# Where the variance sum of a transformer layer is put, and when the layer's weights are loaded and split

## The chip, the cores and the metric

The kernel runs on one core of one Trainium2 chip. The metric is the device time of one execution in microseconds (us); for kernels with more than one run the median is given. One execution was profiled. A core has five engines that run their own instruction streams and meet by semaphores: TensorE (PE, with its weight loads as PEld), VectorE (DVE), ScalarE (ACT), GpSimd (POOL) and SyncE (SP, which here only issues DMAs). PSUM, into which TensorE writes, has 8 banks of 512 float32 columns on each partition.

## The reference, cut to what matters

Four blocks follow each other on 16 sequences of 512 tokens with 256 channels, each as x = x + layernorm(block(layernorm(x))): an RWKV block, a gated MLP with integer weights (GLU), a selective state space block (Mamba), and a transformer of two layers. The change lies in the last one. One of its layers:

```python
h = shift_token(x)
q, k, v = split(h @ wqkv)                   # 8 heads of 64
q, k = rotary_xpos(l2norm(q) * qs, l2norm(k) * ksc)
o = local_attention(q, k, v)                # windows of 128 tokens, each sees itself and the one before
x = x + o @ wo
h = shift_token(x)
h = (h - mean(h)) / sqrt(var(h) + 1e-05) * lg + lb
a, g = split(h @ w1 + b1)                   # 2 x 682 columns
x = x + (a * gelu(g)) @ w2 + b2
```

Here `mean` and `var` are over the 256 channels. `shift_token` moves half of the channels by one token.

## The kernel before, in words

`build` (L73) runs the stages one after the other, with a barrier of all engines between them (`next_stage`): `rwkv_stage`, `glu_stage`, `mamba_stage`, `transformer_layer` for layer 0, `transformer_layer` for layer 1. Channels lie on partitions, in two halves of 128. Products that must be precise are done three times over, with every float32 operand split into a high part (rounded by ScalarE's copy to fp32r) and a low part (the rest, by a subtraction on VectorE or GpSimd): high x high, high x low, low x high.

**The layer's start.** SP issues seven DMAs for the layer's weights and tables (L1262 to L1269): all of `tr_win` (q, k, v and W1) and `tr_wback` (Wo and W2) into the tile `work`, then the rotary tables, their gains, the parameters, the identity and the mask; then the first two sequences. ScalarE and VectorE wait for all seven. ScalarE loads its function table and writes the high parts of all 8404 weight columns in one instruction (L1515); meanwhile VectorE multiplies the rotary tables by their gains (L1660), and then it writes all low parts in one instruction (L1665), which reads the raw weights and the high parts, both in SBUF. Then everything waits for that one: ScalarE makes the high part of the first sequence (L1523), GpSimd its low part (L1799), and TensorE starts with the q and k projections (L1303).

**The ticks.** A layer then runs in ticks, 8 to a sequence (two to each window of 128 tokens). In every tick each engine goes through its part of the order once: the functions called `tick`, one for each engine, are an order written out by hand. In a tick, attention of one half window runs: scores (L1337), masked maximum on VectorE (L1675, four instructions, the first work of VectorE in most ticks), exponentials on ScalarE (L1542), their scaling on VectorE (L1760), the transposes of the probabilities on TensorE (L1348), their copy to SBUF on VectorE (L1785), and, in the next tick, the product with V (L1363). In odd ticks VectorE also turns q and k by the rotary tables (L1704, twice) and GpSimd adds the two parts (L1864); in even ticks VectorE scales them (L1737) and TensorE transposes them (L1325). The scores of a tick wait for the copy L1785 of the tick before.

The second half of a sequence, from the product with Wo to W2, starts 11 ticks after its first tick and is spread over the attention of the next sequences. Its ticks are counted as steps d = 0 to 7; `rel` is the sequence at that step, `old` the one before it, whose last product (W2) falls into steps 1 to 3 of `rel`. Step 2 is where the change bites. In TensorE's order it holds, one after the other: scores, the product with V, the rest of W2's first half for `old` (L1400), the channel sum for the variance of `rel` (L1425), the transposes of the probabilities, a V projection. In VectorE's: the maxima, the norms, the scaling L1760, the two L1704, the second residual of `old` (L1690, which reads W2's first half from PSUM), the copy L1785.

**The banks.** All these results share banks 6 and 7 of PSUM, by the table `bank` (L1206); `order` gives their order in time. `bank_free` finds whose result was in the bank before and waits for its reader. Before the change the bank of the variance, 7, still holds `w20`, the first half of W2's product, so TensorE waits at step 2 for L1690:

```python
pe.wait_ge(G["csum"], nth(i, 1, rel, 0))
if live(old):
    pe.wait_ge(G["z2"], nth(i, CH, old, 0))
channel_sum("var", csq[:, 0])
```

In layer 0, SP writes each finished sequence to `z_next`; in layer 1 a last layer norm and the residual follow, with their sums in bank 7 (`mean2`, `var2`).

Of the kernel before, what the change touches and what calls it, by code (L numbers as in the profile page):

```python
# [72 lines left out]
def build(nc, ins, out):  # L73
    with ExitStack() as ctx:
# [9 lines left out]
        def next_stage():  # L84
# [6 lines left out]
                                      for name in ("x_rw", "x_mid", "z_mid", "z_next"))  # L91
        with ExitStack() as resident:
            ones = resident.enter_context(nc.sbuf_tensor("ones", [P, P], F32))
            eps = resident.enter_context(nc.sbuf_tensor("eps", [P, 2], F32))
            rwkv_stage(nc, sem, ins, ones, eps, x_rw)
            next_stage()
# [476 lines left out]
def glu_stage(nc, sem, per_slot, ins, X, ones, eps, x_rw):  # L573

    with ExitStack() as ctx:
# [6 lines left out]
        Wi = sb("wi", [P, CH * 2 * GLU_H + GLU_HB * C], I32)  # L582

# [7 lines left out]
        rstd = slots("rstd", [P, T])  # L591
# [111 lines left out]
        def _(dve):  # L703
            for s in range(SLOTS):
                nc.vector.memset(rstd[s][:], 0.0).then_inc(x_new[s], 1)
# [3 lines left out]
                .then_inc(w_ready, 1)  # L709
            with dve.Fori(0, TURNS) as i:  # L710
# [41 lines left out]
def mamba_stage(nc, sem, ins, X, ones, eps, x_mid, z_mid):  # L752
# [7 lines left out]
    with ExitStack() as ctx:  # L760
# [70 lines left out]
        def _(sp):  # L831
# [5 lines left out]
            sp.dma_start(ident[:], ins["ident"]).then_inc(w_loaded, 16)  # L837
            with sp.Fori(0, BATCH) as n:
# [309 lines left out]
def transformer_layer(nc, sem, ins, l, z_dram, x_dram, out):  # L1148

    last_layer = l == DEPTH - 1  # L1150
    with ExitStack() as ctx:
# [41 lines left out]
        raw_gain = work[:, W_IN + W_BACK:W_IN + W_BACK + 4 * DH]  # L1193
# [12 lines left out]
        bank = dict(wo0=6, wo1=7, mean=6, w20=7, w21=6, var=7, g0=6, g1=7, g2=6, mean2=7, a0=7, a1=6, var2=7, a2=7,  # L1206
# [13 lines left out]
        w_loaded, w_high, w_ready, consts = (sem(f"tr{l}_" + k) for k in ("w_loaded", "w_high", "w_ready", "consts"))  # L1220
# [32 lines left out]

        def behind(a, t, lag):
# [6 lines left out]
        def _(sp):  # L1261
            sp.dma_start(work[:, 0:W_IN], ins["tr_win"][l].rearrange("p h n -> p (h n)")).then_inc(w_loaded, 16)  # L1262
# [696 lines left out]
```

## Time and profile before

| what | us |
|---|---|
| median of 3 timed runs (lowest to highest) | 6282.54 (6279.98 to 6282.55) |
| the profiled execution | 6276.34 |
| its span, from the first to the last instruction | 6274.6 |
| first DMA issue of layer 0, of layer 1 | 3181.1, 4696.1 |
| busy TensorE, its weight loads, VectorE, ScalarE, GpSimd | 4980.8 (79%), 3267.5 (52%), 4299.4 (69%), 3098.8 (49%), 2053.0 (33%) |

Busy times are sums over an engine's instructions, with overlaps counted once; the mean granted clock of TensorE was 0.905 of its full 2.4 GHz. The sizes of a layer's transfers, by the list of DMA issues: `tr_win` 2922 KB, `tr_wback` 1280, rotary tables 512, gains 128, mask 128, identity 64, parameters 9; one sequence is 512 KB.

In a row of the timeline stand start, duration (both in us), engine, line, operation, and the tiles written and read; xN is the number of instructions merged in the row, and the brackets hold the idle time of the engine before it and what ended that. A tile named `tr_work` can be any of the views that share `work`.

### The profile page before, as it was taken

The numbers are of one execution on the slowest core, as the hardware profiler recorded it, in microseconds if no ns is written. First come the engines' busy times: TensorE is split into PE (matmuls) and PEld (weight loads), VectorE is DVE, ScalarE is ACT, GpSimd is POOL, SyncE is SP. The second block draws the span as 40 slices with busy tenths as digits, with TensorE's granted clock in tenths as the row PEclk, the third lists the DMA queues.
The fourth block names the chain that finished last, engine by engine and source line by source line (L and its number), as shares of the span: only waits on it lengthen the run. The fifth ranks groups of instructions, "written<-read, shape, count | busy, mean of one in ns | idle before, by whom it ended". The sixth has DMA issues, their size and how long they took to land. (4 is left out here: it accounts for less than half of the span.)

```text
span 6274.6 us, 65600 instructions
## 1 busy us (share of the span) xinstructions
PE 4980.8 (79%) x21952; PEld 3267.5 (52%) x21952; DVE 4299.4 (69%) x6544; ACT 3098.8 (49%) x5738; POOL 2053.0 (33%) x1092
## 2 busy tenths in 40 slices
PE   6899887888666666766648898888875988888886
PEld 4666664666322222222226666666654666666664
DVE  6888862222599999999946676667645766666673
ACT  4555543333344444444425566556643665565554
POOL 0222221222244544544512332323321333333333
PEclk8999998999878888888869999999987999999998
DMA  1000002000000000000010000000000000000000
GB/s 46 31 30 24 27 21 76 0 0 0 2 7 13 10 10 13 10 10 13 10 50 11 11 13 13 15 11 15 11 33 21 14 14 18 21 18 18 18 18 21
DMA packets 31734, 112.38 MB, mean 18 GB/s; under 512 B 4752, under 2 KB 5712, under 8 KB 30544
## 3 DMA queue, kind: packets, MB, share of 16 engines
q1 hardware_dynamic: 31440, 108.71, 4.8%
q8 instruction: 154, 2.52, 0.2%
q14 instruction: 140, 1.15, 0.1%
HBM read 66.75 MB, written 41.94 MB: 17 GB/s over the span
## 5 line engine op out<-in xcount | busy, mean ns | idle before, releaser
L1137 POOL TENSOR_TENSOR mb_hc<-mb_h,mb_crow 128x1024 f32<-128x1024 f32 x256 | 646.5, 2528 | 813.3 <-DVE mb_h L1104 733.3
L1675 DVE CUSTOM_DVE_ANT_0 tr_work<-tr_ps,tr_mask 128x256 f32<-128x256 f32 (+1 forms) x1024 | 337.8, 386 | 537.8 <-issue 537.0
L865 PE MATMUL mb_ps<-mb_hc,mb_ident 128*128 128x512 f32 x1024 | 570.9, 688 | 153.0 <-POOL mb_hc L1137 153.0
L1104 DVE TENSOR_TENSOR_SCAN mb_h<-mb_abar,mb_bel 128x1024 f32<-128x1024 f32 x256 | 678.2, 2649 | 4.7
L1542 ACT ACTIVATE tr_work<-tr_work,tr_nmax 128x256 f32<-128x256 f32 (+1 forms) x1024 | 480.8, 471 | 303.0 <-DVE tr_nmax L1675 301.5
L1864 POOL TENSOR_TENSOR tr_work<-tr_work 128x512 f32<-128x512 f32 x256 | 321.6, 1279 | 724.5 <-DVE tr_work L1704 724.5
L943 ACT ACTIVATE mb_abar<-mb_delta,mb_a 128x512 f32<-128x512 f32 x256 | 184.8, 722 | 566.3 <-DVE mb_h L1104 340.5
L865 PEld LDWEIGHTS mb_ps<-mb_hc,mb_ident 128*128 128x128 f32 x1024 | 216.1, 216 | 388.0 <-POOL mb_hc L1137 203.7
L563 POOL TENSOR_TENSOR rw_k2l<-rw_k2f,rw_k2h 128x1024 fp32r<-128x1024 f32 x64 | 168.2, 2630 | 737.6 <-ACT rw_k2h L352 737.6
L1785 DVE COPY tr_work<-tr_ps 128x1024 f32<-128x1024 f32 (+1 forms) x256 | 277.4, 1084 | 171.3 <-PE tr_ps L1348 171.1
L1807 POOL TENSOR_TENSOR tr_hidl<-tr_work,tr_hidh 128x512 fp32r<-128x512 f32 x192 | 246.2, 1296 | 442.4 <-ACT tr_hidh L1571 437.7
L1097 DVE TENSOR_TENSOR mb_bel<-mb_du,mb_ps 128x1024 f32<-128x1024 f32 x256 | 306.2, 1196 | 100.5 <-PE mb_ps L853 99.8
L1348 PE MATMUL tr_ps<-tr_ident,tr_work 128*128 128x128 f32 x1792 | 278.2, 302 | 95.4 <-DVE tr_work L1760 94.7
L1303 PE MATMUL tr_ps<-tr_wh,tr_zh 128*128 128x512 f32 x768 | 283.9, 452 | 84.1 <-POOL tr_zl L1799 84.1
L1760 DVE TENSOR_SCALAR tr_work<-tr_work,tr_rinv 128x256 f32<-128x256 f32 (+1 forms) x1024 | 337.3, 392 | 9.0
L1348 PEld LDWEIGHTS tr_ps<-tr_ident,tr_work 128*128 128x128 f32 x1792 | 230.1, 156 | 172.5 <-DVE tr_work L1760 128.4
L1704 DVE TENSOR_TENSOR tr_work<-tr_ps,tr_rope 128x1024 f32<-128x1024 f32 x256 | 300.4, 1214 | 0.0
L1534 ACT ACTIVATE tr_work<-tr_ps 128x1024 f32<-128x1024 f32 x128 | 131.3, 1026 | 337.9 <-PE tr_ps L1303 337.9
L1337 PE MATMUL tr_ps<-tr_kT,tr_qT 64*128 64x256 f32 (+1 forms) x2048 | 269.4, 381 | 34.6 <-DVE tr_work L1785 19.1
L853 PE MATMUL mb_ps<-mb_rows,mb_pick 96*128 96x512 bf16 x512 | 183.8, 424 | 134.0 <-ACT mb_crow L998 86.4
L1400 PE MATMUL tr_ps<-tr_h2h,tr_wh 128*128 128x512 f32 (+1 forms) x704 | 247.3, 433 | 22.2 <-POOL tr_h2l L1834 9.9
L1363 PE MATMUL tr_ps<-tr_work 128*64 128x128 f32 x3584 | 254.3, 281 | 0.0
(270 smaller groups left out, 12255.2 us busy)
## 6 DMA issues: line engine op xcount, KB each, us to landing
rw_xin<-x_dram SPq DMA_DIRECT2D x16, 512.0 KB, 3.5
rw_xo<-x_dram SPq DMA_DIRECT2D x16, 512.0 KB, 3.5
x_rw<-rw_xo SPq DMA_DIRECT2D x16, 512.0 KB, 2.6
X<-x_rw SPq DMA_DIRECT2D x16, 512.0 KB, 3.2
x_mid<-X SPq DMA_DIRECT2D x16, 512.0 KB, 2.6
z_mid<-mb_z SPq DMA_DIRECT2D x16, 512.0 KB, 2.6
tr_zin<-z_mid SPq DMA_DIRECT2D x16, 512.0 KB, 3.3
z_next<-tr_zf SPq DMA_DIRECT2D x16, 512.0 KB, 3.1
```

The source lines that it names most:

```text
L865: last = nc.tensor.matmul(ps[:, ACC_BANK + h], ident[:], hc[st % DEEP][:, h], start=st == 0, stop=st == N - 1)
L1097: nc.vector.tensor_tensor(bel[st % 2][:], du[:], ps[:, B_BANK + st % 2:B_BANK + st % 2 + 1] .broadcast_to([P, CH, T]), ALU.mult).then_inc( ...
L1104: nc.vector.tensor_tensor_scan(hst[st % DEEP][:].rearrange("p h t -> p (h t)"), abar[st % 2][:].rearrange("p h t -> p (h t)"), bel[st % 2] ...
L1137: nc.gpsimd.tensor_tensor(hc[st % DEEP][:], hst[st % DEEP][:], crow[st % DEEP][:].unsqueeze(1).broadcast_to([P, CH, T]), ALU.mult).then_in ...
L1303: last = nc.tensor.matmul(ps[:, b], zhl[zp][:, h, tok:tok + WIN], Wqkv[wp][:, h, b * INNER:(b + 1) * INNER], start=n == 0 and h == 0, stop ...
L1348: last = nc.tensor.transpose(ps[:, S_BANK + e, at:at + WIN], prob[:, 2 * e + k, blk * WIN:(blk + 1) * WIN], ident[:])
L1542: last = nc.scalar.activation(prob[:, n, first:], prob[:, n, first:], ACT.Exp, scale=-1.0, bias=nmax[:, n:n + 1], accum_out=rsum[:, n:n + 1])
L1675: nc.vector.tensor_tensor_reduce(prob[:, n, first:], both_banks[:, n, first:], mask[:, first:], -1.0, 3.0e38, ALU.add, ALU.min, nmax[:, n: ...
L1704: return nc.vector.tensor_tensor(to.rearrange("p a (h d) -> p a h d", d=DH), ps[:, Q_BANK:Q_BANK + 2].rearrange("p a (h d) -> p a h d", d=DH),
L1760: last = nc.vector.tensor_scalar(prob[:, n, first:], prob[:, n, first:], rinv[:, n:n + 1], None, ALU.mult)
L1785: nc.vector.tensor_copy(tprob[:, :, first:], both_banks[:, :, first:]).then_inc(G["tprob"], 1)
L1864: last = nc.gpsimd.tensor_tensor(dst[:, :, e], dst[:, :, e], src[:, :, 1 - e], ALU.add)
```

## The change

It has four parts.

1. The variance sum goes to bank 6 and `w21` (W2's second half) to bank 7. The wait ahead of the variance becomes the one that `bank_free` finds (the reader of the mean); that ahead of `w21` becomes the reader of `w20`, L1690's first half.
2. The raw q, k, v weights get a tile of their own, `qkv_raw`. For layer 0 it is loaded by SP at the start of the Mamba stage, behind that stage's own small weights; for layer 1 in layer 0, once the first low part is written. At a layer's start ScalarE and VectorE split q, k, v alone, and TensorE starts with those.
3. W1, Wo and W2 are loaded behind the small tables and the first sequence, and split in ticks 2 and 4 of the first sequence, each part at the head of ScalarE's and of VectorE's order in that tick. Their raw values lie in tiles that are not in use yet (`zf`, and views of `work`); TensorE waits for all four parts one tick before the first product with Wo.
4. In the GLU stage the raw integer weights share memory with the work tiles `cen`, `tmp` and `rstd[0]`, and VectorE waits for its own split of the weights before it goes on.

```diff
+        qkv_raw = ctx.enter_context(nc.sbuf_tensor("qkv_raw", [P, CH, 3 * INNER], F32))
+        qkv_loaded = nc.alloc_semaphore("qkv_loaded")
...
@@ glu_stage
-        Wi = sb("wi", [P, CH * 2 * GLU_H + GLU_HB * C], I32)
-        cen = slots("cen", [P, CH, T])
-        tmp = slots("tmp", [P, CH, T])
+        work = sb("work", [P, 2 * SLOTS * CH * T + SLOTS * T])
+        Wi = work[:, 0:CH * 2 * GLU_H + GLU_HB * C].bitcast(I32)
...
                 .then_inc(w_ready, 1)
+            dve.wait_ge(w_ready, 1)
@@ mamba_stage, SP
             sp.dma_start(ident[:], ins["ident"]).then_inc(w_loaded, 16)
+            sp.dma_start(qkv_raw[:], ins["tr_win"][0][:, :, 0:3 * INNER]).then_inc(qkv_loaded, 16)
@@ transformer_layer
-        bank = dict(wo0=6, wo1=7, mean=6, w20=7, w21=6, var=7, g0=6, ...
+        bank = dict(wo0=6, wo1=7, mean=6, w20=7, w21=7, var=6, g0=6, ...
+        parts = [([w[:, :, 0:3 * INNER] for w in win], qkv_raw[:]),
+                 ([w[:, :, 3 * INNER:] for w in win], w1_raw.rearrange("p (h n) -> p h n", h=CH)),
+                 ([w[:, W_IN:W_IN + OB * C] for w in whl], wo_raw),
+                 ([w[:, W_IN + OB * C:] for w in whl], w2_raw)]
@@ SP
-            sp.dma_start(work[:, 0:W_IN], ins["tr_win"][l] ...
-            sp.dma_start(work[:, W_IN:W_IN + W_BACK], ins["tr_wback"][l] ...
+            sp.dma_start(zin[0][:], z_dram[0]).then_inc(zin_loaded[0], 16)
+            # rope, gains, par, ident, mask, each with then_inc(tables, 16)
+            sp.dma_start(w1_raw.rearrange("p (h n) -> p h n", h=CH), ins["tr_win"][l][:, :, 3 * INNER:]) \
                 .then_inc(w_loaded, 16)
+            for to, rows in ((wo_raw, slice(0, OB)), (w2_raw, slice(OB, OB + HID_B))):
+                sp.dma_start(to, ins["tr_wback"][l][:, rows].rearrange("p b n -> p (b n)")).then_inc(w_loaded, 16)
+            sp.dma_start(zin[1][:], z_dram[1]).then_inc(zin_loaded[1], 16)
+            if not last_layer:
+                sp.wait_ge(w_ready, 1)
+                sp.dma_start(qkv_raw[:], ins["tr_win"][l + 1][:, :, 0:3 * INNER]).then_inc(qkv_loaded, 16)
@@ TensorE
-                    if name in ("w20", "w21"):
+                    if name == "w20":
                         wait(pe, G["hidf"], nth(i, HID_B, old, HID_B - 1))
+                    elif name == "w21":
+                        wait(pe, G["z2"], nth(i, CH, old, 0))
...
+                if at_start(i, a, t, (1, 2)):
+                    pe.wait_ge(w_ready, 4)
...
                     pe.wait_ge(G["csum"], nth(i, 1, rel, 0))
-                    if live(old):
-                        pe.wait_ge(G["z2"], nth(i, CH, old, 0))
+                    free("var")
                     channel_sum("var", csq[:, 0])
@@ ScalarE
-            act.wait_ge(w_loaded, 16 * 7)
             ln_exp_tables(nc)
-            nc.scalar.activation(whl[0][:], work[:, 0:W_IN + W_BACK], ACT.Copy).then_inc(w_high, 1)
-            act.wait_ge(w_ready, 1)
+            act.wait_ge(qkv_loaded, 16 * (l + 1))
+            def high_weights(k):
+                (to, _), raw = parts[k]
+                nc.scalar.activation(to, raw, ACT.Copy).then_inc(w_high, 1)
+            high_weights(0)
             act.wait_ge(consts, 1)
...
+                if at_start(i, a, t, (0, 2)):
+                    act.wait_ge(w_loaded, 16 * 3)
+                    high_weights(1)
+                if at_start(i, a, t, (0, 4)):
+                    high_weights(2)
+                    high_weights(3)
@@ VectorE
-            dve.wait_ge(w_loaded, 16 * 7)
+            def low_weights(k):
+                (high, low), raw = parts[k]
+                dve.wait_ge(w_high, k + 1)
+                nc.vector.tensor_tensor(low, raw, high.bitcast(F32), ALU.subtract).then_inc(w_ready, 1)
+            low_weights(0)
+            dve.wait_ge(tables, 16 * 5)
             # the rotary tables times their gains, then_inc(consts, 1)
-            dve.wait_ge(w_high, 1)
-            nc.vector.tensor_tensor(whl[1][:], work[:, 0:W_IN + W_BACK], whl[0][:].bitcast(F32), ALU.subtract) \
-                .then_inc(w_ready, 1)
-            dve.wait_ge(w_ready, 1)
             dve.wait_ge(consts, 1)
...
+                if at_start(i, a, t, (0, 2)):
+                    low_weights(1)
+                if at_start(i, a, t, (0, 4)):
+                    low_weights(2)
+                    low_weights(3)
+                    dve.wait_ge(w_ready, 4)
+                    # the edges of zf set to zero, moved here from the layer's start
```

`at_start(i, a, t, where)` holds in the first turn only, at phase and tick `where`. The parts have 3072 columns (q, k, v), 2772 (W1), 1024 (Wo) and 1536 (W2), together 8404.

## Rows read from the trace of the kernel before

**Rows 1.** The list of waits, whole span: total us, times, longest.

```profile
PE tr_ps L1425 <- DVE tr_zf L1690: 127.4, 28, 4.6
```

**Rows 2.** Timeline, step 2 of the first sequence with an older one, layer 0.

```profile
3417.56 0.42 DVE L1675 CUSTOM_DVE_ANT_0 tr_work<-tr_ps,tr_mask 128x256 f32<-128x256 f32 x1 [2.90 <-issue]
...
3419.53 1.52 PE L1400 MATMUL tr_ps<-tr_hidh,tr_wl 128*128 128x512 f32 x6
...
3421.43 1.14 DVE L1760 TENSOR_SCALAR tr_work<-tr_work,tr_rinv 128x256 f32<-128x256 f32 x4
...
3422.48 2.35 DVE L1704 TENSOR_TENSOR tr_work<-tr_ps,tr_rope 128x1024 f32<-128x1024 f32 x2
...
3424.75 0.74 DVE L1690 SCALAR_TENSOR_TENSOR tr_zf<-tr_ps,tr_par,tr_zf 128x512 f32<-128x512 f32 x1
...
3425.64 2.04 PE L1425 MATMUL tr_ps<-tr_work,tr_ones 128*128 128x512 f32 x2 [4.59 <-DVE tr_zf L1690]
...
3427.47 1.92 PE L1348 MATMUL tr_ps<-tr_ident,tr_work 128*128 128x128 f32 x8
...
3429.43 1.22 DVE L1785 COPY tr_work<-tr_ps 128x1024 f32<-128x1024 f32 x1 [3.93 <-PE tr_ps L1348]
```

**Rows 3.** Timeline, step 2 of the sequence without an older one, layer 0.

```profile
3335.80 0.42 DVE L1675 CUSTOM_DVE_ANT_0 tr_work<-tr_ps,tr_mask 128x256 f32<-128x256 f32 x1 [2.90 <-issue]
...
3336.26 1.13 PE L1425 MATMUL tr_ps<-tr_work,tr_ones 128*128 128x512 f32 x2
...
3342.98 1.21 DVE L1785 COPY tr_work<-tr_ps 128x1024 f32<-128x1024 f32 x1
...
3343.21 2.48 POOL L1864 TENSOR_TENSOR tr_work<-tr_work 128x512 f32<-128x512 f32 x2 [0.16 <-DVE tr_work L1704]
...
3345.52 0.42 DVE L1675 CUSTOM_DVE_ANT_0 tr_work<-tr_ps,tr_mask 128x256 f32<-128x256 f32 x1 [1.32 <-issue]
```

**Rows 4.** Windows: length, busy TensorE, PEld, VectorE, ScalarE, GpSimd (instructions), granted clock, DMA.

```profile
3417.56:3432.85 15.29, 10.70 (x46) 7.37 (x48) 8.84 (x21) 4.80 (x14) 3.70 (x3) 0.78 0.00 0
3432.85:3443.90 11.05, 11.05 (x72) 8.81 (x74) 5.88 (x18) 6.66 (x14) 3.52 (x2) 1.00 0.13 49
3335.80:3345.52 9.72, 5.25 (x34) 3.34 (x36) 8.07 (x20) 4.68 (x14) 4.88 (x3) 1.00 0.00 0
5106.62:5120.62 14.00, 9.48 (x46) 6.41 (x48) 8.83 (x21) 4.80 (x14) 2.47 (x2) 0.88 0.00 0
6110.37:6125.81 15.44, 10.85 (x46) 7.39 (x48) 8.83 (x22) 4.80 (x14) 3.84 (x3) 0.78 0.00 0
```

**Rows 5.** Lines (count: ns min/median/max, first to last start) and timeline, layer starts.

```profile
L1262 SPq DMA_DIRECT2D tr_work<-tr_win_dram x2: 346/348/350, 3181.1 to 4696.1; - x2
...
3196.58 1.28 ACT L63 ACT_TABLE_LOAD   x1 [20.50 <-DMA tr_mask<-tr_mask_dram]
...
L1515 ACT ACTIVATE tr_wh<-tr_work x2: 7206/7206/7206, 3197.9 to 4712.4; 128x8404 fp32r<-128x8404 f32 x2
...
L1665 DVE TENSOR_TENSOR tr_wl<-tr_work,tr_wh x2: 8911/8912/8912, 3205.1 to 4719.7; 128x8404 fp32r<-128x8404 f32 x2
...
3217.60 0.77 PE L1303 MATMUL tr_ps<-tr_wh,tr_zh 128*128 128x512 f32 x1 [42.91 <-POOL tr_zl L1799]
```

**Rows 6.** Timeline, ticks 2 and 4 of the first sequence, layer 0.

```profile
3228.10 2.46 POOL L1864 TENSOR_TENSOR tr_work<-tr_work 128x512 f32<-128x512 f32 x2 [10.64 <-DVE tr_work L1704]
...
3230.59 1.22 DVE L1737 TENSOR_TENSOR tr_work<-tr_work,tr_ss 128x1024 f32<-128x1024 f32 x1 [2.65 <-POOL tr_work L1864]
...
3244.28 0.68 DVE L1785 COPY tr_work<-tr_ps 128x512 f32<-128x512 f32 x1
...
3244.51 2.48 POOL L1864 TENSOR_TENSOR tr_work<-tr_work 128x512 f32<-128x512 f32 x2 [13.95 <-DVE tr_work L1704]
...
3246.38 0.29 DVE L1675 CUSTOM_DVE_ANT_0 tr_work<-tr_ps,tr_mask 128x128 f32<-128x128 f32 x1 [1.42 <-issue]
```

**Rows 7.** Line L1737 of VectorE, whole span: ns min/median/max.

```profile
L1737 DVE TENSOR_TENSOR tr_work<-tr_work,tr_ss x128: 1219/1225/3080, 3230.6 to 6148.1; 128x1024 f32<-128x1024 f32 x128
```

More of the change, by code:

```diff
@@ L587, in glu_stage @@
         PASSES = ((0, 0), (0, 1), (1, 0))
-        cen = slots("cen", [P, CH, T])
-        tmp = slots("tmp", [P, CH, T])
+        work = sb("work", [P, 2 * SLOTS * CH * T + SLOTS * T])
+        Wi = work[:, 0:CH * 2 * GLU_H + GLU_HB * C].bitcast(I32)
+        cen, tmp = ([work[:, (SLOTS * k + s) * CH * T:(SLOTS * k + s + 1) * CH * T].rearrange("p (h t) -> p h t", h=CH)
+                     for s in range(SLOTS)] for k in range(2))
+        rstd = [work[:, 2 * SLOTS * CH * T + s * T:2 * SLOTS * CH * T + (s + 1) * T] for s in range(SLOTS)]
         uhl = [[sb(f"u{part}{s}", [P, CH, T], F32R) for part in "hl"] for s in range(SLOTS)]
-        rstd = slots("rstd", [P, T])
         hid = [[sb(f"hid{part}{s}", [P, GLU_HB, T], F32R) for part in "hl"] for s in range(SLOTS)]
@@ L1145, in _, with transformer_layer @@
             run(pool, step)
-def transformer_layer(nc, sem, ins, l, z_dram, x_dram, out):
+def transformer_layer(nc, sem, ins, l, z_dram, x_dram, out, qkv_raw, qkv_loaded):
     last_layer = l == DEPTH - 1
@@ L1192, in transformer_layer @@
         xo = sb("xo", [P, CH, T]) if last_layer else None
-        raw_gain = work[:, W_IN + W_BACK:W_IN + W_BACK + 4 * DH]
+        raw_gain = zf[1][:].rearrange("p h t -> p (h t)")[:, 0:4 * DH]
+        late = sizes["sq"] + sizes["rot"] + sizes["V"]
+        w1_raw = work[:, late:late + CH * (TR_IN - 3 * INNER)]
+        wo_raw = zf[0][:].rearrange("p h t -> p (h t)")[:, 0:OB * C]
+        w2_raw = view["gate"]
+        assert late + CH * (TR_IN - 3 * INNER) <= sum(sizes.values()) - sizes["gate"] and HID_B * C == sizes["gate"]
         ss = sb("ss", [P, 2 * HEADS])
@@ L1204, in transformer_layer @@
         PASSES = ((0, 0), (0, 1), (1, 0))
-        bank = dict(wo0=6, wo1=7, mean=6, w20=7, w21=6, var=7, g0=6, g1=7, g2=6, mean2=7, a0=7, a1=6, var2=7, a2=7,
+        bank = dict(wo0=6, wo1=7, mean=6, w20=7, w21=7, var=6, g0=6, g1=7, g2=6, mean2=7, a0=7, a1=6, var2=7, a2=7,
                     g3=6, g4=7, x5=6, a3=7, a4=6)
@@ L1252, in run, with at_start @@
             turn(TURNS + 1, -4, -2)
+        def at_start(i, a, t, where):
+            return isinstance(i, int) and i == 0 and (a, t) == where
         def behind(a, t, lag):
@@ L1650, in _ @@
                 nc.vector.memset(part[:, :, 0:1].bitcast(F32), 0.0)
-            for s in range(SLOTS):
-                nc.vector.memset(zf[s][:, :, 0:1], 0.0)
-                nc.vector.memset(zf[s][:, :, T + 1:PAD], 0.0)
             for part in hid:
@@ L1715, in tick @@
                 ra, ga = behind(a, t, ATTEND)
+                if at_start(i, a, t, (0, 2)):
[4 more added lines that the diff above has]
+                    dve.wait_ge(w_ready, 4)
+                    for s in range(SLOTS):
+                        nc.vector.memset(zf[s][:, :, 0:1], 0.0)
+                        nc.vector.memset(zf[s][:, :, T + 1:PAD], 0.0)
                 if d == 0 and live(old):
```

35 lines of the change are left out of this document (16 added, 19 removed).

## The prediction

> **What bounds the kernel now.** I read the busy times first: over the whole span TensorE is busy 79% and VectorE 69%, so neither is full, and the rest sits in waits between them. So the list of waits came next. One row of it belongs to the line that the change renumbers: TensorE stood idle 127.4 us in 28 waits, 4.6 us at the longest, before the channel sum L1425, until VectorE had written L1690 (the second residual) [rows 1]. Of the 16 sequences of a layer the first has no older one beside it and the last no attention ticks, so 14 are left in each of two layers: 28, once per sequence. Then I read the timeline of one such tick, from its first masked maximum to that of the next tick [rows 2], beside the same tick of the one sequence that has no older one [rows 3], and the table of windows over several of them [rows 4]. Last, the start of a transformer layer, where TensorE does nothing for 36 us [rows 5], and the first ticks behind it [rows 6].
>
> In rows 2 the chain is plain. TensorE's products of W2 end at 3419.53 + 1.52 = 3421.05. VectorE scales the probabilities until 3422.57 (L1760), turns q and k (L1704), and only then adds the residual (L1690, to 3425.49). The variance sum waits for that because it writes bank 7, which still holds W2's first half. Behind it in TensorE's order stand the transposes of the probabilities (L1348), which were ready at 3422.57 and start at 3427.47; VectorE waits for them 3.93 us before it can copy (L1785), and the next tick's scores wait for that copy.
>
> **The bank.** With the variance in bank 6, its predecessor there is the mean, long read. The variance can run at 3421.05 and the transposes at 3422.6; even at the slow durations of rows 2 (2.04 and 1.92) they end by 3425.0, before L1690 does (3425.49). So the copy follows L1690 directly: 3425.49 + 1.22 = 3426.71. From the end of the copy to the next tick's first masked maximum rows 3 show 3345.52 - (3342.98 + 1.21) = 1.33, which gives 3428.04, a tick of 10.48 us. A second way: rows 3 are this tick without an older sequence, with the variance unhindered (3336.26), 9.72 us long; L1690's 0.74 on top gives 10.46. They agree; I take 10.47.
>
> The 28 ticks last 14.0 to 15.5 us, 14.66 on the mean; the first, the shortest and the last are in rows 2 and 4 (15.29, 14.00, 15.44). Gain: 28 x (14.66 - 10.47) = **117 us**, with 28 x 3.5 = 98 as the low end (every tick like the shortest) and 28 x 4.9 = 137 as the high end.
>
> What is late next: W2's second half now waits in bank 7 for L1690 at step 3. Behind that wait would stand the q and k transposes, those of the probabilities and the next projections. But TensorE gets there only after it used the copy L1785, which VectorE issues after L1690; the wait is met before it is reached. GpSimd's add for the rotation (L1864) ends in rows 3 at 3345.69, 0.17 into the next tick, while VectorE is still at the four maxima; it stays hidden. The g1 product waits at step 4 for the second L1690, which g0 waited for before: no tighter.
>
> **The start of a layer.** Before: first DMA issued at 3181.1 and 4696.1 (L1262), the last of seven transfers landed at 3196.6, 15.5 us later (the table load's wait), then the high part 7.21 us, the low part 8.91 us [rows 5]; the low part ends at 3214.0 and TensorE starts at 3217.6: 3.6 us for the split of z, which stays. After: ScalarE loads its table at once (1.28) and splits q, k, v, already in SBUF: 3072 of 8404 columns, 7.21 x 0.366 = 2.6; VectorE's low part 8.91 x 0.366 = 3.3. That is 3188.3. The small tables and z go ahead of the big weights: 1.35 MB of the 5.04 MB that took 15.5 us, some 4 us by share, so they are in by then, with about 3 us to spare. The gain on the rope table (1.2, as the operation of the same shape in rows 7) used to lie beside ScalarE's 7.21; now it is on the path: 3189.5. Plus 3.6: TensorE starts at 3193.1 in place of 3217.6, 24.5 us earlier. In layer 1 the low part began 4719.7 - 4696.1 = 23.6 after the first DMA, not 24.0, so 24.1. I take 24 each: **48**, with 42 as the low end, if the tables land 3 us later than VectorE is ready.
>
> The rest of the split does not vanish; it moves into ticks 2 and 4 of the first sequence. Before, VectorE there waits for others: for GpSimd's add until 3230.56 in tick 2, and between the copy's end 3244.96 and the maximum at 3246.38 in tick 4, beside an add that ends at 3246.99 [rows 6]. W1's low part is 2772 columns, 2.94 us, from 3228.0 (when L1704 ends and the add starts) at the earliest: L1737 starts at 3230.94 or later, 0.4 late. Wo's and W2's are 2560 columns, 2.71, to 3247.7: 1.3 late. That is the low bound, 1.7 per layer. The other end: L1737, two inputs in SBUF like the low parts, lasts 1.22 in general and 3.08 at the longest [rows 7]. If each low part first stood until GpSimd's add is through, W1's would run from 3230.56 to 3233.5 (2.9 late) and the others from 3247.0 to 3249.7 (3.3 late): 6.2. I take the middle, 4 per layer, since ScalarE's high part (2.4 us) has to come first too: **8 lost**, 3 to 13.
>
> The Trainium skill (SBUF — State Buffer, section Who interferes with whom) speaks against this place: a VectorE instruction with both inputs in SBUF contends with a GpSimd instruction that reads SBUF. The spread of L1737 agrees; by the rule the sum would take 6.2 per layer in place of 4.
>
> **At nothing.** The q, k, v transfer of layer 0 is one more SP issue (0.35 us, L1262) ahead of a loop whose first wait is for a finished sequence of the Mamba stage; ScalarE wants it only when the next stage starts, so there is no price. That of layer 1 is issued behind SP's new wait for the first low part; queued behind are only the loads and stores of sequences, first wanted a whole sequence later. The GLU stage's weights now lie where its work tiles are; VectorE already stood behind that split before it touched a tile, so the added wait on its own last instruction is 0.1 us at most, between 0 and that.
>
> **Sum.** The profiled execution took 6276.34 (span 6274.6, 1.7 around it). 6276.3 - 117 - 48 + 8 = 6119. The median of the timed runs is 6282.54, 6.2 above the profiled one; what is removed is the same, so the forecast for the median is 6282.5 - 157, about **6126 us**.
>
> **Rivals.**
> 1. *The clock still falls in that tick.* Granted clock is 0.78 in the 15.3 and 15.4 us ticks and 0.88 in the 14.0 one [rows 4]: 1.4 us between them is its price. If every tick still paid it: 28 x 1.4 = 39 back, 6165. Against it: without the wait (3335.80) the clock was 1.00, though TensorE was busy for only 5.25 of 9.72 us. The Trainium skill (TensorE: Matmul & The Clock Gate, section A second HAM failure mode) says that brief pauses between groups of matmuls can also send the clock back and forth. 0.12.
> 2. *The wait moves to step 3.* If W2's second half stood in bank 7 as long as the variance did, only the starts are gained: 6282.5 - 40 = 6243. VectorE's order above speaks against it. 0.05, of it 0.02 that the starts are eaten too and the time is the same.
> 3. *The weights aren't there early.* If ScalarE's or VectorE's first part waits as before, the starts give nothing and the late parts still cost 8: 6282.5 - 117 + 8 = 6173. 0.05.
> 4. *More is gained*: other ticks lose their slow stretches with this one, some 1.4 us in every one: 39 more, 6087. 0.05.
> 5. *Slower: step 3 runs at half clock.* Its tick is all TensorE, 11.05 of 11.05 us at clock 1.00, following directly on the slow tick [rows 4]. Without the wait the fall could come there instead; at half clock the tick would be 11 longer. 28 x 11 = 308 lost against 157 gained: 6434. It decides from 157 / 28 = 5.6 us per sequence, half the tick. In rows 2 the fall comes with an idle TensorE, which this change removes. 0.03.
>
> **Numbers.** The forecast has 0.70. Its own range is 6282.5 - (137 + 48 - 3) = 6100 to 6282.5 - (98 + 42 - 13) = 6156; with rivals 1, 3 and 4 about 6090 to 6174, in which some 0.9 lies. Faster by over 0.2% (12.6 us, what a measurement here can tell from no change): 0.70 + 0.12 + 0.03 + 0.05 + 0.05 = 0.95; same 0.02; slower 0.03.
>
> **What would show it.** The row of L1425 behind L1690 gone from the waits; that tick 10.5 us long at clock 1.00; its copy L1785 directly behind L1690. TensorE's first product 12 us after the first DMA of a layer, and L1737 of the first sequence 0.4 to 3 us later against it. Wrong would be: a new TensorE wait at step 3, or such a tick above 11.5 us, or a layer start above 18 us.

## The result

The changed kernel takes **6110.1 us** (median of 4 runs, 6108.9 to 6114.2) against 6281.3 for the kernel before on the same chip (4 runs, 6278.8 to 6282.6): a ratio of **0.9729, 95% interval 0.9712 to 0.9746**, 171 us less. The forecast was 6126, range 6090 to 6174. The profiled execution took 6114.2 with a span of 6112.4, 162.2 less than the span of before; TensorE's mean granted clock rose from 0.905 to 0.916.

Some lines have new numbers (in the experiments they shift by a few more): the masked maximum L1675 is now L1710, the scores L1337 are L1359, the channel sums L1425 are L1447, the second residual L1690 is L1725, the scaling of the probabilities L1760 is L1804, the copy L1785 is L1829, the transposes of the probabilities L1348 are L1370, the rotary products L1704 are L1739, GpSimd's add L1864 is L1908, the scaling of q and k L1737 is L1781, the projections L1303 are L1325, the high parts L1515 are L1543, the low parts L1665 are L1694, the gain on the rope table L1660 is L1699 and the high part of z L1523 is L1552.

First the answer to [rows 1]: what TensorE stood idle for ahead of any channel sum, by the view of that line (total us, times). This view counts the idle time of the weight loads too: in the kernel before, the 127.4 us of the products (28 times) and another 49.2 of the weight loads (10 times) make one row of it.

```profile
  DVE tr_zf L1690: 176.6, 38
```

The changed kernel:

```profile
its engine sat idle before it (us, times) until:
  POOL tr_xo L1886: 47.4, 27
  issue: 10.2, 7
  POOL tr_work L1871: 4.9, 4
  POOL tr_xo L1882: 4.5, 2
  POOL tr_work L1868: 3.3, 4
```

The wait behind the second residual is gone; its line is not among the releasers. Another row of the list of waits has grown, from the kernel before to the changed one:

```profile
PE tr_ps L1337 <- DVE tr_work L1785: 19.1, 20, 2.3
```

```profile
PE tr_ps L1359 <- DVE tr_work L1829: 64.8, 48, 2.3
```

It has 28 more waits, one in each of the 28 ticks: the scores of step 3 now wait for the copy of step 2, as the prediction's chain has it, 46.4 us in all (1.66 each) in place of 127.4. They lie ahead of the maximum that begins step 3, so the length of the step 2 tick holds them. Next the timeline of the tick of [rows 2], changed kernel.

```profile
3396.46 0.42 DVE L1710 CUSTOM_DVE_ANT_0 tr_work<-tr_ps,tr_mask 128x256 f32<-128x256 f32 x1 [2.89 <-issue]
...
3399.80 1.02 PE L1447 MATMUL tr_ps<-tr_work,tr_ones 128*128 128x512 f32 x2
...
3400.33 1.14 DVE L1804 TENSOR_SCALAR tr_work<-tr_work,tr_rinv 128x256 f32<-128x256 f32 x4
...
3401.38 2.35 DVE L1739 TENSOR_TENSOR tr_work<-tr_ps,tr_rope 128x1024 f32<-128x1024 f32 x2
3401.52 0.86 PEld L1370 LDWEIGHTS tr_ps<-tr_ident,tr_work 128*128 128x128 f32 x8 [1.53 <-DVE tr_work L1804]
...
3403.65 0.74 DVE L1725 SCALAR_TENSOR_TENSOR tr_zf<-tr_ps,tr_par,tr_zf 128x512 f32<-128x512 f32 x1
...
3404.31 1.21 DVE L1829 COPY tr_work<-tr_ps 128x1024 f32<-128x1024 f32 x1
3404.63 2.49 POOL L1908 TENSOR_TENSOR tr_work<-tr_work 128x512 f32<-128x512 f32 x2
...
3406.85 0.42 DVE L1710 CUSTOM_DVE_ANT_0 tr_work<-tr_ps,tr_mask 128x256 f32<-128x256 f32 x1 [1.33 <-issue]
```

From the scaling to the copy's end VectorE has no idle time: scaling, rotary products, residual and copy follow each other, and TensorE's channel sum and transposes (begun at 3399.80 and 3401.52) lie beside them. The tick is 3406.85 - 3396.46 = 10.39 us. The windows that answer [rows 4], columns as there: this tick, the step 3 behind it, the tick without an older sequence, and two ticks of the first sequence (5 to 6 and 7 to 8), changed kernel.

```profile
3396.46:3406.85 10.39, 8.02 (x46) 5.60 (x48) 8.74 (x22) 4.80 (x14) 4.56 (x3) 1.00 0.00 0
3406.85:3417.86 11.01, 11.01 (x72) 8.81 (x74) 5.87 (x17) 6.66 (x14) 2.66 (x2) 1.00 0.13 49
3316.20:3325.92 9.72, 5.24 (x34) 3.34 (x36) 8.08 (x20) 4.68 (x14) 4.89 (x3) 1.00 0.00 0
3239.59:3249.65 10.06, 5.53 (x32) 4.24 (x34) 8.08 (x20) 3.48 (x12) 2.52 (x2) 0.83 0.00 0
3258.66:3268.87 10.21, 6.12 (x40) 4.41 (x42) 8.08 (x21) 4.36 (x13) 2.50 (x2) 0.83 0.01 2
```

The same two ticks of the first sequence, kernel before:

```profile
3256.45:3267.90 11.45, 6.92 (x32) 5.02 (x33) 8.08 (x21) 3.47 (x12) 2.50 (x2) 0.70 0.00 1
3276.87:3288.35 11.48, 7.39 (x40) 5.47 (x42) 8.08 (x20) 4.42 (x13) 2.74 (x3) 0.70 0.01 2
```

The tick that was 14.0 to 15.5 us long at clock 0.77 to 0.88 is 10.39 at 1.00 (the full 2.4 GHz) in all 28 cases, and step 3 behind it stays at 1.00. Over the 28 ticks TensorE's busy time falls from 283.0 to 224.6 us with the same work and its idle time from 127.6 to 66.3: about half of the gain is the idle time, the other half the products that no longer run at the lower clock. No run separates the two. The two ticks of the first sequence are a gain that was not in the sum; more on it below. The layer's start, answering [rows 5], timeline of the changed kernel:

```profile
3181.72 1.28 ACT L63 ACT_TABLE_LOAD   x1 [5.05 <-PEq L88]
...
3183.01 2.76 ACT L1543 ACTIVATE tr_wh<-qkv_raw 128x3072 fp32r<-128x3072 f32 x1
3185.81 3.36 DVE L1694 TENSOR_TENSOR tr_wl<-qkv_raw,tr_wh 128x3072 fp32r<-128x3072 f32 x1 [2.68 <-ACT tr_wh L1543]
3189.08 1.22 DVE L1699 TENSOR_TENSOR tr_rope<-tr_rope,tr_zf 128x1024 f32<-128x1024 f32 x1
3190.33 1.06 ACT L1552 ACTIVATE tr_zh<-tr_zin 128x1024 fp32r<-128x1024 f32 x1 [4.56 <-DVE tr_rope L1699]
```

Nothing in it waits for a transfer. TensorE's first product starts at 3193.87, 12.16 us after the layer's first DMA (3181.71), in place of 36.47; in layer 1 it is 12.17 in place of 36.03. Last, the ticks of [rows 6], changed kernel:

```profile
3204.34 1.26 POOL L1908 TENSOR_TENSOR tr_work<-tr_work 128x512 f32<-128x512 f32 x1 [10.61 <-DVE tr_work L1739]
...
3204.34 5.27 POOL L1908 TENSOR_TENSOR tr_work<-tr_work 128x512 f32<-128x512 f32 x2 [10.61 <-DVE tr_work L1739]
...
3204.86 3.64 DVE L1694 TENSOR_TENSOR tr_wl<-tr_work,tr_wh 128x2772 fp32r<-128x2772 f32 x1 [0.67 <-ACT tr_wh L1543]
3209.65 1.23 DVE L1781 TENSOR_TENSOR tr_work<-tr_work,tr_ss 128x1024 f32<-128x1024 f32 x1 [1.14 <-POOL tr_work L1908]
...
3224.05 3.46 POOL L1908 TENSOR_TENSOR tr_work<-tr_work 128x512 f32<-128x512 f32 x2 [14.44 <-DVE tr_work L1739]
3224.42 1.97 DVE L1694 TENSOR_TENSOR tr_wl<-tr_zf,tr_wh 128x1024 fp32r<-128x1024 f32 x1
3226.31 2.81 DVE L1694 TENSOR_TENSOR tr_wl<-tr_work,tr_wh 128x1536 fp32r<-128x1536 f32 x1
```

The first row is the first of the two adds that the second row merges. It takes its usual 1.26 us; the second add ends at 3209.61, and VectorE's scaling L1781 waits for it. Before, the pair took 2.46.

**Where the time went**, span against span. A tick is taken from its first masked maximum to that of the next; the first maximum of a layer stands in tick 3 of the first sequence.

| part | before | after | difference, us |
|---|---|---|---|
| the 28 ticks of step 2 with an older sequence | 410.5 | 290.9 | -119.6 |
| first DMA to first product, both layers | 72.50 | 24.33 | -48.2 |
| late parts, both layers: first product to the maximum of tick 3 (40.81 before, 48.91 after), and from there to that of tick 4 (15.07, 21.65) | 55.88 | 70.56 | +14.7 |
| all other ticks of both layers | | | -13.6 |
| stages ahead (+0.6) and tails of the layers (+3.1, +0.8) | | | +4.5 |
| sum | 6274.6 | 6112.4 | -162.2 |

### The profile page after: what moved, and what is told of

Same layout as the page of the kernel before. It is cut to its first block and busy times, and to the rows that moved or that the text cites. A ratio compares the mean times of both kernels' runs of the same rounds, so it can differ in the third digit from the quotient of the medians.

```text
span 6112.4 us, 65628 instructions
## 1 busy us (share of the span) xinstructions
PE 4922.8 (81%) x21952; PEld 3226.5 (53%) x21952; DVE 4302.8 (70%) x6550; ACT 3098.9 (51%) x5744; POOL 2060.8 (34%) x1092
## 5 line engine op out<-in xcount | busy, mean ns | idle before, releaser
L1710 DVE CUSTOM_DVE_ANT_0 tr_work<-tr_ps,tr_mask 128x256 f32<-128x256 f32 (+1 forms) x1024 | 337.8, 386 | 517.5 <-issue 517.5
L1908 POOL TENSOR_TENSOR tr_work<-tr_work 128x512 f32<-128x512 f32 x256 | 328.0, 1302 | 725.1 <-DVE tr_work L1739 725.1
L1370 PE MATMUL tr_ps<-tr_ident,tr_work 128*128 128x128 f32 x1792 | 254.6, 284 | 116.6 <-DVE tr_work L1804 116.2
L1804 DVE TENSOR_SCALAR tr_work<-tr_work,tr_rinv 128x256 f32<-128x256 f32 (+1 forms) x1024 | 339.1, 394 | 9.0
L1829 DVE COPY tr_work<-tr_ps 128x1024 f32<-128x1024 f32 (+1 forms) x256 | 277.5, 1084 | 71.6 <-PE tr_ps L1370 71.4
L1359 PE MATMUL tr_ps<-tr_kT,tr_qT 64*128 64x256 f32 (+1 forms) x2048 | 266.4, 378 | 76.1 <-DVE tr_work L1829 64.8
L1325 PE MATMUL tr_ps<-tr_wh,tr_zh 128*128 128x512 f32 x768 | 278.0, 444 | 35.9 <-POOL tr_zl L1843 35.9
L1370 PEld LDWEIGHTS tr_ps<-tr_ident,tr_work 128*128 128x128 f32 x1792 | 204.4, 144 | 185.0 <-DVE tr_work L1804 171.8
L1739 DVE TENSOR_TENSOR tr_work<-tr_ps,tr_rope 128x1024 f32<-128x1024 f32 x256 | 300.6, 1216 | 0.0
L1563 ACT ACTIVATE tr_work<-tr_ps 128x1024 f32<-128x1024 f32 x128 | 131.1, 1024 | 333.7 <-PE tr_ps L1325 333.7
L1359 PEld LDWEIGHTS tr_ps<-tr_kT,tr_qT 64*128 64x128 f32 x2048 | 174.3, 189 | 180.5 <-issue 169.7
```

The costliest lines, as they stand in the source:

```text
L1325: last = nc.tensor.matmul(ps[:, b], zhl[zp][:, h, tok:tok + WIN], Wqkv[wp][:, h, b * INNER:(b + 1) * INNER], start=n == 0 and h == 0, stop ...
L1359: last = nc.tensor.matmul(ps[:, S_BANK + e, k * 2 * WIN + first:(k + 1) * 2 * WIN], qT[rows, b], kT[rows, b, (w - 1) * WIN + first:(w + 1) ...
L1370: last = nc.tensor.transpose(ps[:, S_BANK + e, at:at + WIN], prob[:, 2 * e + k, blk * WIN:(blk + 1) * WIN], ident[:])
L1710: nc.vector.tensor_tensor_reduce(prob[:, n, first:], both_banks[:, n, first:], mask[:, first:], -1.0, 3.0e38, ALU.add, ALU.min, nmax[:, n: ...
L1739: return nc.vector.tensor_tensor(to.rearrange("p a (h d) -> p a h d", d=DH), ps[:, Q_BANK:Q_BANK + 2].rearrange("p a (h d) -> p a h d", d=DH),
L1804: last = nc.vector.tensor_scalar(prob[:, n, first:], prob[:, n, first:], rinv[:, n:n + 1], None, ALU.mult)
```

## The experiments

Ten kernels were run in three groups. Each group shared a chip and its runs of the kernel before: 6282.97 us in the first, 6283.0 in the second, 6279.81 in the third.

**1. The bank alone.** The kernel before with the first of the change's four parts:

```diff
-        bank = dict(wo0=6, wo1=7, mean=6, w20=7, w21=6, var=7, g0=6, ...
+        bank = dict(wo0=6, wo1=7, mean=6, w20=7, w21=7, var=6, g0=6, ...
...
-                    if live(old):
-                        pe.wait_ge(G["z2"], nth(i, CH, old, 0))
+                    free("var")
                     channel_sum("var", csq[:, 0])
```

> The kernel before with the bank part alone (variance in bank 6, W2's second half in bank 7, the waits that follow). Theory: the removed wait is worth 119.6 us in the 28 ticks by the two traces (14.66 to 10.39 each), whatever happens at a layer's start, and some 8 us more in other ticks that lose slow stretches: 6281 - 120 to 128, 6153 to 6161, tick 10.4 us. Rival: bank and loads help each other (171 timed against 162 in the traces), and the bank alone gives under 110: above 6171.

Measured: 6150.6 us, ratio 0.9794 (0.9778 to 0.9811), 132 less and 2.4 below the theory's range. All 28 ticks are 10.39 us, sum 290.9; that is 119.7 of the 127.5 between the two spans. The largest of the other differences is step 5 of layer 1 with 4.7 (188.6 to 183.9); as these 14 ticks take 179.4 to 189.9 in the other kernels with the new banks and `var2` in its old place, it is within their spread.

**2. The loads alone.** The changed kernel with the old banks and the old wait.

> The changed kernel with the banks and waits of before; early load and split in parts kept. Theory: starts 24.3 and 23.9 us shorter, ticks 2 and 4 of the first sequence 3.3 to 4.8 us longer each in both layers (14.7 in all), a step 2 tick still 14 to 15.5: a gain of 33, 6248. Rival: the late parts hide after all, since the first sequence has slack behind them: a gain of 45 or more, below 6236.

Measured: 6247.6 us, ratio 0.9941 (0.9924 to 0.9957), 35 less. The starts are 12.16 and 12.17 and the 28 ticks 14.0 to 15.5 again. 132.4 + 35.3 = 167.7 against 171.2 for both: the parts add up, within what the intervals can tell.

**3. The wait back.** The changed kernel, variance still in bank 6, with nothing but the old wait put back in front of it:

```diff
                     free("var")
+                    if live(old):
+                        pe.wait_ge(G["z2"], nth(i, CH, old, 0))
                     channel_sum("var", csq[:, 0])
```

> The changed kernel, variance still in bank 6, but TensorE waits again for the second residual L1690's counterpart before the variance sum. Theory: the wait is all, the bank number nothing: the step 2 tick is 14 to 15.5 us again and the time that of loads_alone, 6248 within 8. Rival: bank 6 helps by itself (its reader, or W2's halves in one bank): at least 20 below loads_alone.

Measured: 6246.5 us, ratio 0.9941 (0.9924 to 0.9958). The ticks' sum is 410.6 again (201.1 + 209.5), and the view of the channel sums has the wait as in the kernel before:

```profile
  DVE tr_zf L1727: 176.6, 38
```

So the gain is the wait's; the number of the bank does nothing but allow it to go.

**4. Another way to the same wait.** The kernel before, with VectorE's order changed in place of the bank, so that the residual that TensorE waits for comes 2.35 us earlier:

```diff
+                if d == 2 and live(old):
+                    residual2(i, old, 0)
                 # the two rotary products L1704
...
-                if d == 2 and live(old):
-                    residual2(i, old, 0)
```

> The kernel before, banks and waits untouched; VectorE adds the second residual of step 2 (L1690) before it turns q and k (L1704, twice) instead of after. Theory: what costs is that transposes and copy come after L1704 and L1690; now L1690 ends at 3423.3 in the clock of the first such tick, variance and transposes (1.0 each) end by 3425.4, beside L1704, and the copy follows L1704: tick 10.5 us, 6281 - 117 = 6164. Rival: a TensorE that idles 2.2 us there falls to its lower clock; variance and transposes last 2.04 and 1.92, the copy comes 2 us later, the tick is 12.3 to 13.2: a gain of 40 to 66, 6215 to 6241.

Measured: 6184.3 us, ratio 0.984 (0.9824 to 0.9857): 99 less, between the two theories. The tick is 10.39 in 22 of 28 cases and 11.9 at clock 0.86 in six: there the rival's lower clock shows, at 1.5 us; what decides between the two was not found. But step 3, 11.0 in the changed kernel, is 11.8 wherever step 2 is 10.39. The windows of one such pair (step 2, step 3) and of the first slow step 2 say that the clock is not what costs in step 3:

```profile
3509.26:3519.64 10.38, 8.04 (x46) 5.60 (x47) 8.73 (x21) 4.80 (x14) 2.01 (x1) 1.00 0.00 0
3519.64:3531.46 11.82, 11.46 (x72) 8.73 (x74) 5.89 (x17) 6.65 (x14) 5.24 (x4) 1.00 0.12 46
3424.84:3436.75 11.91, 9.59 (x46) 6.92 (x48) 8.83 (x22) 4.80 (x14) 3.53 (x2) 0.86 0.00 0
```

Step 3 is long at clock 1.00. Its timeline shows why (numbers of lines as before):

```profile
3515.07 1.10 PE L1425 MATMUL tr_ps<-tr_work,tr_ones 128*128 128x512 f32 x2 [2.31 <-DVE tr_zf L1690]
...
3517.63 2.37 POOL L1830 TENSOR_TENSOR tr_work<-tr_work 128x1024 f32<-128x1024 f32 x1 [9.42 <-ACT tr_work L1611]
...
3519.96 2.53 POOL L1864 TENSOR_TENSOR tr_work<-tr_work 128x512 f32<-128x512 f32 x2
...
3522.52 1.23 DVE L1737 TENSOR_TENSOR tr_work<-tr_work,tr_ss 128x1024 f32<-128x1024 f32 x1 [1.42 <-POOL tr_work L1864]
```

The variance still comes 5.8 us into the tick (3.3 in the changed kernel). So GpSimd's normalization L1830, which needs it, ends at 3520.00, its add for the rotation stands behind it in GpSimd's order, and VectorE waits 1.42 us for that add in the next tick. In the changed kernel the add runs from 3404.63 to 3407.12, 0.27 into the next tick, and nobody waits. Neither theory had named this wait: the delay of the variance was handed on through GpSimd's queue. The trace has it in step 3 of just the 22 sequences with a short step 2. The kernel before has the same wait, shorter (0.2 to 1.0 us), in 16 of its 28 steps 3, and the changed kernel in none. Where the spans differ (45.9 us from the bank alone): step 2 9.0, step 3 17.1, step 7 of layer 0 9.4, step 5 of layer 1 4.8, the stages ahead 6.3. The last three have no cause in the edit that any run shows.

**5. The changed kernel once more**, as the measure for the next three.

> The changed kernel once more, as the measure for the three kernels beside it. Theory: 6104 to 6117 us, first product 12.2 us after the layer's first DMA, its ticks 2 and 4 together 6.5 and 8.1 us longer than before in the two layers.

Measured: 6112.7 us (6108.7 to 6117.4), ratio 0.9728 (0.9713 to 0.9742), with the start at 12.17 us and the stretch with ticks 2 and 4, from the first product to the maximum of tick 4, 6.5 and 8.1 us longer than before in the two layers, all as expected.

**6. What the early load is worth.** The q, k, v weights issued at the layer's own start:

```diff
@@ mamba_stage, SP
-            sp.dma_start(qkv_raw[:], ins["tr_win"][0][:, :, 0:3 * INNER]).then_inc(qkv_loaded, 16)
@@ transformer_layer, SP
+            sp.dma_start(qkv_raw[:], ins["tr_win"][l][:, :, 0:3 * INNER]).then_inc(qkv_loaded, 16)
             sp.dma_start(zin[0][:], z_dram[0]).then_inc(zin_loaded[0], 16)
...
-            if not last_layer:
-                sp.wait_ge(w_ready, 1)
-                sp.dma_start(qkv_raw[:], ins["tr_win"][l + 1][:, :, 0:3 * INNER]).then_inc(qkv_loaded, 16)
```

> The changed kernel with one thing taken back: the q, k, v weights are issued at the layer's own start, first on SP's queue, and no longer during the stage ahead. Theory (the split of W1, Wo and W2 and the order of the table loads on ScalarE make most of the shorter start): the transfer, alone at the head of the queue, lands some 6 to 7 us after the first DMA, as W1 does now (6.4 to 6.8 us), the split then runs as before, and the first product comes 16 to 18 us after the first DMA in place of 12.2: 8 to 12 us in two layers, 6118 to 6122 us. Rival (the load ahead of time makes most of it): the first product comes 25 to 36 us after the first DMA, 26 to 48 us more, 6136 to 6158 us.

Measured: 6125.6 us, ratio 0.9749 (0.9734 to 0.9763), 13 more than the changed kernel and 3.6 above the theory's range, though the start came as it said. Timeline of the start:

```profile
3178.94 0.58 SPq L1279 DMA_DIRECT2D qkv_raw<-tr_win_dram  x1
...
3185.63 2.76 ACT L1540 ACTIVATE tr_wh<-qkv_raw 128x3072 fp32r<-128x3072 f32 x1 [5.40 <-DMA qkv_raw<-tr_win_dram]
...
3196.49 1.19 PE L1322 MATMUL tr_ps<-tr_wh,tr_zh 128*128 128x512 f32 x2 [23.99 <-POOL tr_zl L1840]
```

The start is 17.55 us in place of 12.17, 5.4 more in layer 0 and 5.3 in layer 1. So of the 24.3 us gained at layer 0's start the load ahead of time is worth 5.4. The rest needs no early load. With q, k, v alone at the head of the queue ScalarE starts 6.69 us after the first DMA, in place of 16.7 (the 15.45 until the last transfer, and the table's 1.28 behind it): 10.0. The two instructions of the split are shorter by (7.21 - 2.76) + (8.91 - 3.36) = 10.0, less 1.22 for the gain on the rope table, now on the path. With the 5.4 that is 24.2.

**7 and 8. The late parts elsewhere.** Part 1 in tick 1 and parts 2 and 3 in tick 3, for ScalarE and VectorE alike (the diff); and all three in tick 1.

```diff
-                if at_start(i, a, t, (0, 2)):
+                if at_start(i, a, t, (0, 1)):
...
-                if at_start(i, a, t, (0, 4)):
+                if at_start(i, a, t, (0, 3)):
```

> The changed kernel with the late parts of the split moved one tick forward: part 1 in tick 1 and parts 2 and 3 in tick 3 of the first sequence, in place of ticks 2 and 4, where GpSimd's add runs beside them. Theory (the late parts cost what they cost because they run beside GpSimd's add and ahead of what waits for it): in ticks 1 and 3 ScalarE and VectorE stand idle for 7 us or more, the parts fit in there, and 5 to 7 us of each layer's 6.5 to 8.1 come back: 6096 to 6101 us. Rival (the parts cost the same wherever they stand, because VectorE's other work queues behind them): ticks 1 and 3 grow by what ticks 2 and 4 give back, within 3 us of the changed kernel.

> The changed kernel with all three late parts of the split in tick 1 of the first sequence. Theory (free room beside GpSimd's absence decides): the weights have landed by then, but three low parts (3.05 and about 1.2 and 1.8 us on VectorE) run past the end of tick 1's idle time by some 2 to 3 us, so of 6.5 to 8.1 us a layer 3 to 5 come back: 6100 to 6104 us, a little behind the kernel with ticks 1 and 3. Rival (they cost the same wherever they stand): within 3 us of the changed kernel.

Measured: 6101.2 us for ticks 1 and 3 (ratio 0.971, 0.9696 to 0.9725), 6105.2 for tick 1 alone (0.9714, 0.9699 to 0.9728), the one at the upper end of the theory's range, the other 1.2 above it. The intervals overlap that of the changed kernel, so the reading rests on the traces. With ticks 1 and 3 both distances are back in layer 0 at those of before (21.37 and 7.54 against 21.24 and 7.54) and in layer 1 at those of the bank alone (21.04 and 7.54 against 21.14 and 7.54), and the lengthened durations are gone; here in the timeline, ticks 1 to 3 of layer 0:

```profile
3193.83 3.05 DVE L1694 TENSOR_TENSOR tr_wl<-tr_work,tr_wh 128x2772 fp32r<-128x2772 f32 x1 [6.32 <-ACT tr_wh L1543]
...
3201.47 2.46 POOL L1908 TENSOR_TENSOR tr_work<-tr_work 128x512 f32<-128x512 f32 x2 [10.54 <-DVE tr_work L1739]
...
3208.83 1.23 DVE L1694 TENSOR_TENSOR tr_wl<-tr_zf,tr_wh 128x1024 fp32r<-128x1024 f32 x1 [3.63 <-ACT tr_wh L1543]
3210.20 1.76 DVE L1694 TENSOR_TENSOR tr_wl<-tr_work,tr_wh 128x1536 fp32r<-128x1536 f32 x1
3212.46 0.29 DVE L1710 CUSTOM_DVE_ANT_0 tr_work<-tr_ps,tr_mask 128x128 f32<-128x128 f32 x1 [0.34 <-issue]
```

The same instructions cost 6.5 us in ticks 2 and 4 of layer 0, beside GpSimd's add, and 0.1 in an idle stretch. With all three in tick 1 the durations are as short (3.05, 1.22, 1.75), but VectorE comes to its next work of that tick 2.5 us after it was ready, so in layer 0 only the tick from maximum 3 to 4 comes back: 24.18 and 7.53.

**9 and 10. Ticks 1 and 3 again, and one more wait moved.** The kernel of ticks 1 and 3 once more, and on top of it the same thought applied to the wait that now leads the list of TensorE's channel sums (47.4 us, for GpSimd's add L1886 in step 5 of layer 1): the sum moved behind work that waits for nothing.

```diff
-                if last_layer and d == 5 and live(old):
-                    pe.wait_ge(G["csum2"], nth(i, 1, old, 0))
-                    free("var2")
-                    channel_sum("var2", xo[:, 0])
...
                 if t % 2 == 0 and live(a):
                     project_qk(i, a, w)
+                if last_layer and d == 5 and live(old):
+                    pe.wait_ge(G["csum2"], nth(i, 1, old, 0))
+                    free("var2")
+                    channel_sum("var2", xo[:, 0])
```

> The kernel with the late parts in ticks 1 and 3 once more, as the measure for the one beside it: 6093 to 6107 us.

> The kernel with the late parts in ticks 1 and 3, and one more edit on TensorE, of the same kind as the change's first part: in the last layer, step 5, the channel sum var2 of the older sequence stands behind project_qk and no longer ahead of it. Theory (an in-order engine's wait costs what is queued behind it, so it should stand behind the work that waits for nothing): the wait of 1.2 to 1.4 us for GpSimd's add in that step disappears behind 12 products of q and k, the tick of step 5 in layer 1 falls from 13.0 us to 11.6, in some 14 ticks 17 to 20 us, and a few us more where the clock then stays up: 6076 to 6086 us. Rival (ScalarE's logarithm of var2, moved later by the 3 us of those products, holds up ScalarE's copy of q, k, v behind it, and this the next tick's start): step 6 grows by what step 5 gives back, 6095 us or more.

Measured: 6096.1 us (ratio 0.9703, 0.9689 to 0.9716) and **6078.7 us** (0.9674, 0.9661 to 0.9687). TensorE's idle time ahead of a channel sum for L1886, first without and then with the last edit:

```profile
  POOL tr_xo L1886: 46.0, 27
```

```profile
  POOL tr_xo L1886: 18.2, 6
```

The tick of step 5 in layer 1 falls from 13.0 us to 11.5, as expected; its 14 go from 185.7 to 160.9, and step 6 gives back 2.2 (143.2 to 145.4). That is 22.6 between ticks, 19.0 between spans and 17.5 between medians. The 22.6 is partly spread, as the 14 ticks took 179.4 in run 7, the same kernel.

## Why the prediction came out as it did

**The bank: right.** It said 10.48 by one way and 10.46 by the other; every one of the 28 ticks is 10.39, and 119.6 came for 117. The chain is the one it described: VectorE has no gap between L1739 and the copy, and the transposes lie beside it. Run 3 shows that the wait alone is the cause.

**What is late next: right in the 28 ticks.** W2's second half waits for the residual in none of the steps 3 (11.01 us at clock 1.00), and GpSimd's add ends 0.27 us into the next tick where 0.17 was read from [rows 3]. Run 4 shows how near this was: with the variance 2.5 us later in the tick, that add becomes the new wait. One case was left out: behind the last attention tick of each layer no copy stands ahead, and there W2's second half does wait for L1725, 0.84 us each time.

**The starts: right**, 48.2 for 48, and by the steps: high part 2.76 for 2.6, low part 3.36 for 3.3, 1.22 for the gain, then 3190.30 to 3193.87, 3.57 for 3.6. The tables were in before VectorE wanted them, but not by the 3 us that the prediction had: the last of the five, the mask, landed 5.7 and 6.4 us after the layer's first DMA in the two layers, not some 4, and the spare time was 1.7 and 1.0 us.

**The late parts: the mis-sized term.** 8 was predicted and 14.7 measured. In layer 0 it is 3.27 + 3.28 = 6.55, above even the high end of 6.2. In layer 1 it is 4.83 + 3.30; of this, 1.6 is due to the kernel before, whose layer 1 began with 19.57 us where the bank alone had 21.14 for the same instructions. The step that failed is the choice of the middle, 4, between "the low part runs beside the add" (1.7) and "it stands until the add is through" (6.2): there was no state in between. The rows of after show the two engines taking turns. VectorE's low part begins 0.52 us after the first add and takes 3.64 where it takes 3.05 alone; the second add is through 1.11 us after the low part's end, and so takes 4.01 us in all (3205.60 to 3209.61) where half of the pair's 2.46 is usual. The prediction let VectorE alone pay; here GpSimd paid the more, and VectorE's next instruction waited for GpSimd. In tick 4 it is the other way: 1.97 and 2.81 on VectorE for 1.23 and 1.76, and one more us on the adds. Runs 7 and 8, with the same instructions away from the add, have the short durations again.

The longer durations are not the whole price, though. With a low part of 3.05, L1781 could have started at 3207.91 in place of 3209.65; with 1.23 and 1.76 the low parts of tick 4 would have ended at 3227.41 in place of 3229.12. By this estimate from the rows 1.74 + 1.71 = 3.45 of the 6.55 us are the taking of turns, and the rest comes from the place: work that has to be done ahead of what waits for it, the more so as ScalarE's high part let the low part begin 0.52 us behind the add. Runs 7 and 8 move both at once; that three low parts in tick 1, at their short durations, still put off VectorE's next work by 2.5 us shows the second part by itself.

The Trainium skill (SBUF — State Buffer, section Who interferes with whom) has a VectorE instruction with both inputs in SBUF contend with a GpSimd instruction that reads SBUF, and the page calls the shared ports an exclusive lock. The trace agrees: 5.27 us for two adds and a low part that alone take 2.46 + 3.05 = 5.51. The sum by that rule, 6.2 a layer, was the better one.

**Not in the sum: 13.6 us in other ticks.** 4.4 of it lie in the first sequences, whose ticks are shorter where the clock is lowered for less of the time (0.83 for 0.70 in the windows above). Rival 4 had slow stretches go elsewhere too, but together with the wait of step 2; these ticks come ahead of the first such wait, and the bank alone leaves them as they were (71.3 us in the first sequence of each layer against 71.3 and 70.7 before, 68.9 and 68.8 in the changed kernel). The first sequences know two patterns: the ticks 5 to 6 and 7 to 8 are 11.2 to 11.5 us in some runs and 10.0 to 10.2 in others, with the same instructions. The three kernels with the old start (before, the bank alone, VectorE's order) have the long one in all six layers; of the eighteen layers with the new start twelve have the short one, among them all four of the changed kernel's two profiled executions. (Ticks 1 and 3 had one of each, and so had the late load.) So the new start goes with the short pattern but does not fix it, and what picks it was not found. 0.8 lie in the second sequences and 8.5 in steps 3 to 7 of the others, at most 2.3 in one step of one layer. Of those, step 3's (155.3 and 155.4 to 154.2 each) are gained in every kernel without the wait at step 2: the short wait of VectorE for GpSimd's add named in experiment 4 is gone there. The others move by up to 1.8 between the two profiled executions of the changed kernel, so that part of them is no more than spread.

**The sum and the number.** The span lost 162.2 us where 157 was forecast, and that is nearer than the terms were: 6.7 too little was taken for the late parts, and the 13.6 was not counted; the two have opposite signs. The last 9 us to the median are between executions, not in the kernel: the median gained 171.2, the profiled executions 162.2. The profiled one of after was the slowest of its four runs, and that of before lay 2.5 us below the fastest of its four timed runs; single runs of the changed kernel spread from 6108.7 to 6117.4.

**The rivals.** The clock that still falls in the tick: not so, 1.00 in it. The Trainium skill (TensorE: Matmul & The Clock Gate, section A second HAM failure mode) speaks of pauses between groups of matmuls that send the clock back and forth; TensorE still pauses in this tick (8.02 of 10.39 us busy), and the trace shows no fall in it. The wait moved to step 3, the weights not there early, and step 3 at half clock: none of these is in the trace (11.01 us at 1.00 in step 3, 12.2 us to the first product).

## What to carry to other kernels

A wait that stands in an in-order engine's list costs everything queued behind it, so look first at what forces it to stand there: here the neighbour in a PSUM bank, in the last experiment merely the place in the list. When a piece of work is moved into "idle" time, check which engine is running beside it on the same memory. If two rows let you choose between free overlap and taking turns, price one of the two, not the middle. And a delay that is shortened but not removed can turn up in the queue of a third engine, as in experiment 4.

## What was not expected of the hardware

Two elementwise instructions on VectorE and GpSimd, both reading two tiles in SBUF, did not slow each other a little but ran nearly one after the other, and either engine could be the one that stood: GpSimd's second add took 4.01 us for 1.2 in tick 2, VectorE's low parts 1.97 and 2.81 for 1.23 and 1.76 in tick 4. A run of the same instructions in the same order can settle in one of two clock patterns (0.70 or 0.83 in a tick), which is worth some 2 us in each layer's first sequence (68.6 to 68.9 us against 70.7 to 71.5).
